# Two layers of attention and experts on one core: layer 1's scatters begun in its routing stage, expert weights loaded ahead of the scattered rows, square roots moved to the front, last stores moved into routing

### What does this kernel compute?

```python
x = x + L0_attn(xn) + L0_ffn(xn)          # xn = layernorm(x)
xn = layernorm(x)
x = x + L1_attn(xn) + L1_ffn(xn)          # single head, causal

def L1_ffn(x, ...):
    xn = layernorm(x) * ln_g + ln_b
    abel = gelu(xn @ abel_w + abel_b)
    tw, ti = top_k(xn @ gate_w_moe + gate_b_moe, 2)
    tw = softmax(tw)
    h = gelu(einsum('bsd,edf->besf', xn, w1) + b1)
    eo = einsum('besf,efd->besd', h, w2) + b2
    moe = einsum('besd,bse->bsd', eo, wdense)       # wdense from tw, ti
    rot = expm(gens[0]) @ expm(gens[1]) @ expm(gens[2])
    nonabel = moe @ rot
    g = sigmoid(concat([abel, nonabel]) @ mix_w + mix_b)
    return x + abel * (1 - g) + nonabel * g
```

### What does the change do?

Layer 0: ScalarE loads the square root's table with a dummy operation and takes the roots of the first two tiles before it scales the generators. The six stores of the last tile are issued at the beginning of the routing stage and no longer at the end of the first stage. Layer 1: VectorE signals once the slots are written; GpSimd names the rows in the routing stage and issues two of the 64 scatters there. Rows are renamed for the second choice in two halves, each as soon as its half of the first scatters has landed. SyncE splits the vector copies in three, and issues the first two steps' weights ahead of its wait for the scatters, the rows behind it.

```diff
+        def store(sp, t, part):
+            for qk in range(2):
+                dst = parts_of(qk, t // 2 * ROW_PARTS)[part, :, :, t % 2 * TILE:(t % 2 + 1) * TILE]
+                sp.dma_start(dst.rearrange("d h t -> h d t"), parts[t % 3][:, part, qk, :])\
+                    .then_inc(parts_stored[t % 3], 16)
...
                 for t in range(NTILE):
                     for part, ready in enumerate((first_ready, middle_ready, low_ready)):
-                        sp.wait_ge(ready, t + 1)
-                        store(t, part)
+                        if t < NTILE - 1:
+                            sp.wait_ge(ready, t + 1)
+                            store(sp, t, part)
...
+                act.wait_ge(consts, POOL_READY)
+                act.activation(warm0[:], eps[:], ACT.Sqrt)
+                for t in range(AHEAD):
+                    root(t)
                 act.wait_ge(gens_in, 16)
                 act.activation(A[:, 0], E[:, 0], ACT.Copy, scale=2.0 ** -SQUARINGS).then_inc(scaled, 1)
+                take_rows(0)
                 act.wait_ge(scaled, 1)
                 act.activation(E[:, 0], A[:, 0], ACT.Copy, scale=1.0 / DEGREE).then_inc(scaled, 1)
-                act.wait_ge(consts, POOL_READY)
-                for t in range(AHEAD):
-                    root(t)
-                take_rows(0)
                 for t in range(NTILE):
                     first_part(t)
...
+                    cnt.settle()
+                    dve.sem_inc(slots_ready[layer], 1)
...
-        def name_rows(pool, choice, named):
-
-            pool.iota(XN[:, :, D].bitcast(U32), [[P, NBLK]], base=choice * N, channel_multiplier=1).then_inc(named, 1)
+        def name_rows(pool, choice, named, blocks=range(NBLK)):
+
+            first, count = blocks[0], len(blocks)
+            pool.iota(XN[:, first:first + count, D].bitcast(U32), [[P, count]], base=choice * N + first * P,
+                      channel_multiplier=1).then_inc(named, 1)
...
             def begin_loads(sp):
+                for part in range(3):
+                    store(sp, NTILE - 1, part)
                 for t in range(NTILE - 2, NTILE):
                     sp.wait_ge(parts_stored[t % 3], stored_of(t))
                 first_loads(sp, (0, 1))
...
-        route(1, 2, *squarings(4, SQUARINGS + NROT - 1), sync=load_early)
+        SECTIONS = (range(NBLK // 2), range(NBLK // 2, NBLK))
+        EARLY_SENDS = 2
+        named1, scattered1 = sem("named1"), [sem(f"scattered1_{i}") for i in range(2)]
+
+        def begin_scatter(pool):
+            name_rows(pool, 0, named1)
+            pool.wait_ge(named1, 1)
+            pool.wait_ge(slots_ready[1], 1)
+            scatter_rows(pool, 1, scattered1[0], (0,), SECTIONS[0][:EARLY_SENDS])
+
+        route(1, 2, *squarings(4, SQUARINGS + NROT - 1), sync=load_early, gpsimd=begin_scatter)
...
                 def first_steps():
-                    sp.wait_ge(scattered, 16 * 2 * NBLK)
                     experts = {}
                     for s in range(2):
                         know_experts(sp, s, experts)
+                        load_weights(sp, s, experts, u1, 0, (f1_w1,), u1_in)
+                    for done in scattered1:
+                        sp.wait_ge(done, 16 * NBLK)
+                    for s in range(2):
                         load_step_rows(sp, 1, s, xs1, rows_in1)
-                        load_weights(sp, s, experts, u1, 0, (f1_w1,), u1_in)
 
                 vectors(range(NGRAN // 3))
                 for b in range(2):
                     sp.wait_ge(s_ready, (b + 1) * BLK)
                     load_queries(sp, b + 2)
-                vectors(range(NGRAN // 3, NGRAN))
+                    vectors(range((b + 1) * NGRAN // 3, (b + 2) * NGRAN // 3))
                 first_steps()
 
             @block.gpsimd
             def _(pool):
-                for choice in range(2):
-                    if choice:
-                        pool.wait_ge(scattered, 16 * NBLK)
-                    name_rows(pool, choice, named)
-                    pool.wait_ge(named, choice + 1)
-                    scatter_rows(pool, 1, scattered, (choice,))
-                pool.wait_ge(scattered, 16 * 2 * NBLK)
+                scatter_rows(pool, 1, scattered1[0], (0,), SECTIONS[0][EARLY_SENDS:])
+                scatter_rows(pool, 1, scattered1[1], (0,), SECTIONS[1])
+                for i, (blocks, done) in enumerate(zip(SECTIONS, scattered1)):
+                    pool.wait_ge(done, 16 * len(blocks))
+                    name_rows(pool, 1, named1, blocks)
+                    pool.wait_ge(named1, 2 + i)
+                    scatter_rows(pool, 1, done, (1,), blocks)
+                for done in scattered1:
+                    pool.wait_ge(done, 16 * NBLK)
```

More of the change, by code:

```diff
@@ L258, in stored_of @@
             return 16 * 6 * (t // 3 + 1)
+        SIZE = 3 * 2 * TILE
+        spare = probs[:].rearrange("p s h t -> p (s h t)").bitcast(BF16)
+        assert NTILE % 3 == 2
+        parts = [spare[:, i * SIZE:(i + 1) * SIZE].rearrange("p (k q t) -> p k q t", k=3, q=2) for i in range(2)]
+        def store(sp, t, part):
[3 more added lines that the diff above has]
+                    .then_inc(parts_stored[t % 3], 16)
         with phase() as c:
@@ L272, in two_layers @@
             wide_k = sb("wide_k", [P, 3 * HALF], BF16, c)
+            warm0 = sb("warm0", [P, 1], F32, c)
             x_in = [sem(f"x_in{b}", c) for b in range(BATCH)]
@@ L281, in two_layers @@
             block = c.enter_context(nc.Block(no_gpsimd_drain=True))
[L282 to L285, removed]
             parts.append(parts_mid)
@@ L317, in _ @@
             def _(sp):
[L318 to L322, removed]
                 for b in range(BATCH):
@@ L594, in squarings @@
             return range(first, end), multiply, take
+        slots_ready = [sem(f"slots_ready{i}") for i in range(2)]
         def route(layer, early, rounds, multiply, take, sync=None, gpsimd=None, spare=None):
@@ L1853, in two_layers @@
             rden = sb("rden", [P, BLK], F32, c)
-            (t_ready, t_out, dve_steps, s_ready, bias_ready, p_ready, y_ready, y_out, scattered, named) = (
+            (t_ready, t_out, dve_steps, s_ready, bias_ready, p_ready, y_ready, y_out) = (
                 sem(f"{n}_a", c) for n in ("t_ready", "t_out", "dve_steps", "s_ready", "bias_ready", "p_ready",
-                                           "y_ready", "y_out", "scattered", "named"))
+                                           "y_ready", "y_out"))
             block = c.enter_context(nc.Block(no_gpsimd_drain=True))
```

### What did one profiled run look like?

The page is one execution under the profiler, slowest core; times in us unless marked ns, Lnnn a source line. Parts: engine busy times, 40 slices in busy tenths (PEclk is TensorE's granted clock), DMA queues, the critical chain, the costliest instruction groups (busy, mean ns, idle before and its releaser), DMA issues. The chain is left out here.

```text
span 1131.6 us, 25794 instructions
## 1 busy us (share of the span) xinstructions
PE 997.1 (88%) x8789; PEld 668.2 (59%) x8789; DVE 785.4 (69%) x2367; ACT 708.4 (63%) x1262; POOL 332.2 (29%) x458
## 2 busy tenths in 40 slices
PE   5968999999999999999869999976889978999974
PEld 3761333333333333333349999964667768999953
DVE  5759898888888888889138888848664433333346
ACT  4630466666666666666758888837835548777553
POOL 2031277600000000000003555540027642666620
PEclk9985799999999999999889999997989998999988
DMA  5531632331113111300426666323053384444252
GB/s 142 141 103 56 213 95 90 87 103 43 38 37 100 46 37 37 97 16 2 135 59 195 201 199 201 119 77 90 1 141 101 102 115 139 154 147 158 77 149 77
DMA packets 130390, 116.46 MB, mean 103 GB/s; under 512 B 26643, under 2 KB 115068, under 8 KB 130266
## 3 DMA queue, kind: packets, MB, share of 16 engines
q1 hardware_dynamic: 117466, 85.11, 28.3%
q0 software_dynamic: 11680, 29.36, 7.7%
q10 hardware_dynamic: 1120, 0.40, 0.2%
HBM read 74.35 MB, written 39.55 MB: 101 GB/s over the span
## 5 line engine op out<-in xcount | busy, mean ns | idle before, releaser
L1139 ACT ACTIVATE probs<-ps 128x1024 f32<-128x1024 f32 (+3 forms) x384 | 290.8, 812 | 188.1 <-PE ps L1048 132.0
L1166 DVE CUSTOM_DVE_ANT_0 masked<-ps,strip_q 128x384 bf16<-128x384 f32 (+3 forms) x512 | 233.1, 485 | 24.4 <-PE ps L1011 19.9
L1011 PE MATMUL ps<-ks,qs 48*128 48x512 bf16 (+3 forms) x768 | 228.1, 346 | 17.3 <-DVE maxima L1166 6.1
L1271 POOL DMA_INDIRECT y_rows<-y,places x156 | 156.9, 1006 | 136.1 <-DVE y L1303 91.6
L1169 DVE TENSOR_REDUCE maxima<-ps 128x1 f32<-128x512 f32 x256 | 176.3, 689 | 22.8 <-PE ps L1011 19.9
L1064 PE MATMUL ps<-probs,vs 128*32 128x256 f32 (+3 forms) x2048 | 177.9, 423 | 0.3 <-ACT o_sb L1129 0.3
L1011 PEld LDWEIGHTS ps<-ks,qs 48*128 48x128 bf16 x768 | 63.7, 94 | 185.9 <-DVE maxima L1166 49.9
L1038 PE MATMUL ps<-qs,ks 51*128 51x512 bf16 (+3 forms) x768 | 153.0, 333 | 9.3 <-ACT probs L1139 7.4
L718 POOL DMA_INDIRECT x_slots<-XN,slot_of x128 | 125.1, 977 | 59.2 <-issue 37.7
L828 POOL COPY vs<-V 128x256 f32<-128x256 f32 x16 | 6.3, 405 | 240.8 <-PE ps L1064 240.8
L2124 ACT ACTIVATE hid<-ps,vec 128x256 f32<-128x256 f32 x156 | 59.3, 495 | 28.0 <-PE ps L1255 28.0
(11 more groups left out here) (263 smaller groups left out, 1762.1 us busy)
## 6 DMA issues: line engine op xcount, KB each, us to landing
x_slots<-blank POOLq DMA_DIRECT2D x6, 1872.0 KB, 13.0
w<-in_L_ffn_w_dram SPq DMA_DIRECT2D x86, 128.0 KB, 3.5
wg<-in_L_ffn_wg_dram SPq DMA_DIRECT2D x39, 256.0 KB
picked<-in_L_ffn_w_dram SPq DMA_DIRECT2D x39, 256.0 KB
picked<-y_rows SPq DMA_DIRECT2D x32, 256.0 KB, 5.2
xs<-x_slots SPq DMA_DIRECT2D x19, 288.0 KB, 3.0
picked<-x_slots SPq DMA_DIRECT2D x19, 288.0 KB
qk_parts<-probs SPq DMA_DIRECT2D x36, 128.0 KB, 2.4
```

The lines of the kernel that those rows point to most:

```text
L1011: pe.matmul(ps[:, bank, 0:w], qs[g][rows, a, qb * P:(qb + 1) * P], ks[g][rows, a, kt * TILE:kt * TILE + w], start=True, stop=True).then_in ...
L1139: act.activation(probs[:, s % 2, 2 * pair:2 * pair + 2, 0:w], ps[:, 2 + 2 * (k % 2):4 + 2 * (k % 2), 0:w], ACT.Exp)\
L1166: dve.tensor_tensor_reduce(masked[:, BANKS.index(bank), 0:w], ps[:, bank, 0:w], strip_q[:, TILE - w:], 1.0, NEG, ALU.add, ALU.max, accum_o ...
L1271: pool.indirect_dma_start(y_rows[layer], bass.IndirectOffsetOnAxis(ap=places[:, s % PLACES, j:j + 1], axis=0), y[:, s % 2, j, :], None, bo ...
```

### What were the times without the change?

| | before |
|---|---|
| median of 3 runs | 1138.99 us (1133.98 to 1153.12) |
| the profiled execution, its span | 1133.3 us, 1131.6 us |
| TensorE / VectorE / ScalarE / GpSimd busy | 88% / 69% / 63% / 29% |
| last VectorE operation of the first stage | starts at 61.97 us, 0.18 us long |
| first work of layer 0's routing stage | 64.93 us |
| last slot numbers of layer 1 written (VectorE) | 834.02 us, 0.20 us long |
| layer 1's first scatter issued, last scatter issued | 838.15 us, 921.95 us |
| one scatter on GpSimd | 0.97 us busy, 0.30 us to the next |

### Faster or slower?

Faster: a run takes 0.85% less time than it did.

| | before | with the change |
|---|---|---|
| median, 11 runs each | 1137.07 us (1131.81 to 1155.78) | 1130.17 us (1125.30 to 1148.28) |
| ratio of the two | | 0.9915, 95% interval 0.9889 to 0.9941 |

The kernel is faster by 0.85% (0.59% to 1.11%), less than 2%; 1131.5 us, range 1124 to 1139, had been forecast. The ratio is not the quotient of the two medians, which is 0.9939.

The account below looks back on a forecast made before the run. The prediction took TensorE (88% busy) to bound the core, idle behind other engines at the three changed places. 2.7 + 3.1 = about 6 us, against earlier runs of 1134 to 1153 us, gave 1131.5 us, range 1124 to 1139.

Parts of the forecast that it names:

- the first term: Start and layer 0's routing: square roots first and moved stores together, 2 to 3.5 us, entered in the sum as 2.7.
- Square roots first: Start: VectorE waits 2.69 us for the first two tiles' roots; the first normalization would start about 2.6 us earlier.
- and the whole first stage with it: First stage: all of it would start about 2.6 us earlier, along with the first normalization.
- Last stores out of the first stage: End of first stage: without the last tile's six stores, the barrier falls about 1.4 us earlier.
- SyncE takes the wait over: Layer 0's routing: stores ahead of loads make SyncE end at 81.3 us at worst, against 79.3 us for ScalarE's squarings.
- End of layer 1's attention: Layer 1: scatters land near 921 us, attention ends the stage at about 930.0 us, 3.1 us earlier.
- The price: Layer 1's routing: two early scatters, about 1.3 us each, may hold the stage 0.4 us longer, included in the estimate.
- split vectors, early weights and earlier scatters together: Layer 1's attention: SyncE then waits only for the scatters, which start about 3.7 us earlier and lose one gap.

### Why the forecast of about 6 us held, and which of its steps missed

The main cause of the measured gain is that three waits for work that nobody needed yet were shortened. A stage ends when the last engine reaches its barrier. At two barriers SyncE was that engine, with DMA issues, while TensorE, VectorE and ScalarE were through: these waits fell by 1.83 and 3.43 us. At the start VectorE waited for two square roots, and its first stage ended 2.08 us earlier without that wait. With a routing stage that is 0.77 us longer, the edited stretches are 6.6 us shorter in the trace, of 1131.6. The forecast named these three waits and gave about 6 us: 2.7 for start and stores together, 3.1 for the end of layer 1's attention. That the sum came so near is in part luck: the first term was 1.2 us too small, the second 0.4 us too large, and both errors come from steps named below. Point by point:

- **Square roots first: 2.6 us forecast for the whole first stage, 1.6 to 2.5 us measured.** VectorE's first reciprocal ran 2.42 us earlier (10.80 to 8.38 us), close to the idle time of 2.69 us that stood in brackets ahead of it. Its last operation of the first stage started 2.08 us earlier (61.97 to 59.89). In four further profiled executions with the square roots first it started at 59.49, 59.55, 60.29 and 60.37 us. So the step "and the whole first stage with it" nearly held in some executions and lost up to 1 us in others. The loss arises between tiles 0 and 1. ScalarE's first split came 2.34 us earlier for tile 0, 1.68 for tile 1 (22.18 to 20.50 us) and 2.08 for tile 2 (28.32 to 26.24 us); from there on a tile took 5.74 us in both kernels. Between the splits of tiles 0 and 1, TensorE's four transposes took 1.00 us where they had taken 0.60; in the execution with 59.55 us they took 0.60 again, and tile 1 too came 2.40 us earlier. TensorE starts the stage at the lower pace (its first 128x512 products took 1.03 us each, those of tile 1 0.55 us), and work that now starts earlier falls more into that pace. The granted clock on record reads 1.00 through these 20 us, so what changes the pace is not shown.
- **Last stores out of the first stage: barrier 1.4 us earlier forecast, 1.83 us measured.** VectorE's idle time at the barrier was 2.82 us with the stores in the first stage, before and with the rest of the change, and 0.99 us without them. The forecast took the distance from VectorE's end to SyncE's last issue, 1.47 us; the rest is that the stage opened 1.35 us behind SyncE's last issue before, and 0.99 us behind VectorE's end now.
- **"SyncE takes the wait over" in layer 0's routing stage: wrong.** The forecast had SyncE end at 81.3 us against 79.3 us for the squarings. It ended at 79.12 us, ahead of the squarings at 79.43 us, and the stage was as long as before (20.04 us against 20.05). It is now close: SyncE is 0.3 us ahead of the squarings, where it was 4.1 us ahead before (79.24 against 83.35 us). Two terms were mis-sized: 3.4 us from the last store to the first load held the barrier, which no longer lies between them (1.8 us was measured), and a store was taken at the 0.79 us of a row whose time held waits for data, where six issued in a row were through 3.7 us after the stage's start, 0.6 us each. So start and stores gave 3.9 us together, above the 2 to 3.5 us forecast.
- **End of layer 1's attention: 3.1 us forecast net, 3.43 - 0.77 = 2.7 us measured.** The gap between the last result and the expert stage fell from 4.24 to 0.81 us. The price was taken too low: with two scatters of 0.97 us in it, the routing stage grew by 0.77 us, not 0.4. GpSimd was the last at that barrier: its second scatter ended at 836.10 us, ScalarE at 835.06 us. With no scatter in the stage ScalarE ended it, and it was 0.64 us shorter (16.70 us against 17.34).
- **Which part of the edit frees SyncE.** The forecast put it down to split vectors, early weights and earlier scatters together. The split of the vector copies is the part that matters most: before, SyncE stood still from 863 us, behind its first query load, to 876.14 us, its second, and then copied 26 granules' vectors at 1.87 us each until 925.85 us; the change puts 13 of them between the two query loads, which fills that wait, and ends the copies at 912.41 us. The second query load is then issued only at 886.88 us, 10.7 us later, which did not lengthen the attention (91.00 us against 91.18). With SyncE's order of before and the early scatters kept, the gap was 3.50 us; with nothing but the split added to the kernel before it was 2.27 us, as the scatters then held SyncE. Beside the split either of the other two was enough: the gap was 0.81 us with all scatters issued as before and the weights ahead, and 0.81 us with early scatters and the weights issued behind them. Weights ahead without the split were not run; that they would not do is argued only, from the vectors' end at 925.85 us. The early scatters are thus redundant here, and cost 0.64 us of the routing stage.
- **The amount.** Timed twice, the change gave ratios of 0.9915 (0.9889 to 0.9941) and 0.9944 (0.9913 to 0.9975); 6.6 us are 0.9942. The traces show no further saving: the stretch between the edited ones was 2.6 us longer in the one execution, and 9.6 us longer again in another of the same kernel, whose mean granted clock was 0.934 instead of 0.948. The times scatter with the granted clock: one straight line of time over mean granted clock, with the same slope for all kernels, through 88 of the timed executions gives 0.83 us for each 0.001. As an estimate by that line, at equal clock the change is 6.2 us (5.4 to 7.1) faster than before in the first timing and 6.3 us (5.5 to 7.1) in the second (before's executions are those of the second). With all scatters issued as before it is 7.3 us (6.5 to 8.1), with SyncE's order of before 5.0 us (4.2 to 5.7), with the last stores back in the first stage 4.2 us (3.4 to 5.1). The edited stretches of their traces give 6.6, 7.4, 4.3 and 4.3 us, each within its interval. So the lower ratios, 0.9915 for the change and 0.9897 (0.9863 to 0.9930) with the scatters as before, and the 0.9997 (0.9959 to 1.0036) with the stores back, need no further saving or cost to be explained.

Two rules of the Trainium skill bear on this. The page DMA: Bandwidth & Descriptors, section Issuing engines are not separate DMA queues, says that issuing from several engines saves only the sequencer's time, usually small beside the transfer. Here that time was what counted: a granule's two small copies held SyncE for 1.87 us, of which the rows show 0.50 and 0.45 us as issue, and the 26 behind the second query load kept a barrier waiting. The page ScalarE: Activation LUTs, section What ACT_TABLE_LOAD costs, gives about 1283 ns for the load and a drain of about 1380 ns with it. The trace agrees with the load (1.28 us) and shows no drain of that size here: before, ScalarE's preceding copy ended at 9.15 us, the load ran from 9.18 to 10.46 us and the root began at 10.47 us. What is measured decides: the switch cost 1.3 us here.

### What carries over to other kernels?

Where stages are divided by barriers, look at who comes last to each, the engine that only issues DMAs included: its issues are not counted as busy, but a list of small copies with register reads between them can hold the whole core. Put such a list into that engine's own earlier waits, and see how much slack it has left where you add to it. When several edits aim at one wait, undo them one by one: what is enough makes the others redundant, and they may still cost something elsewhere. When timings scatter by more than the effect, compare executions at equal granted clock, and the short stretches that were edited. And when a wait is priced from the time between two rows, ask whether a barrier or a wait for data lies between them that the change removes as well.

### What did the runs show of the hardware?

- The barrier let engines go 0.81 to 0.99 us after the last one's end where that was VectorE (928.10 to 928.91 us, 60.07 to 61.06 us), 0.94 to 0.96 us after SyncE's last issue at the end of layer 1's attention (before 932.11 to 933.07 us), and behind GpSimd's second scatter 1.00 us for TensorE and 1.23 us for GpSimd itself.
- Rows became loadable at different times behind the last scatter: SyncE issued the first row load 1.4 us after the scatter's end where its last load before had been issued 4.7 us ahead of that end (923.50 to 924.88 us), and 3.5 us after it (917.72 to 921.23 us) where four weight loads of 256 KB had been issued in the 4 us ahead. That the weights delayed the scatters' landing is a reading of these two rows, not something that a run isolated; here it cost nothing.
- The same kernel's long middle stretch took 738.66 and 748.25 us in two executions, with mean granted clocks of 0.948 and 0.934: more than the whole effect of this change. Over 88 executions of five kernels, 0.001 of mean granted clock went with 0.83 us (a fitted line, an estimate).
